# One gather in 64 fetched as single rows on SyncE's queue, in a two-layer graph network

**Profiler page.** The page is one execution under the profiler, slowest core; times in us unless marked ns, Lnnn a source line. Parts: engine busy times, 40 slices in busy tenths (PEclk is TensorE's granted clock), DMA queues, the critical chain, the costliest instruction groups (busy, mean ns, idle before and its releaser), DMA issues.

```text
span 8586.1 us, 80134 instructions
## 1 busy us (share of the span) xinstructions
PE 5341.2 (62%) x15268; PEld 2661.4 (31%) x15268; DVE 3588.2 (42%) x4605; ACT 1768.0 (21%) x2866; POOL 6309.8 (73%) x6572
## 2 busy tenths in 40 slices
PE   6777777777777777777325555555555555555551
PEld 3333333333333333333212222222222222222220
DVE  5544454544444454455623333333333333333333
ACT  2111111111111111111102222222222222222220
POOL 2777777777777777777777777777777777777777
PEclk9999999999999999999855555555555555555555
DMA  2333333333333333333112222222222222222221
GB/s 75 92 90 90 90 91 91 92 90 90 90 90 92 91 92 90 90 90 91 43 42 78 77 80 77 78 77 79 79 77 78 77 79 79 78 77 78 78 79 43
DMA packets 480577, 695.77 MB, mean 81 GB/s; under 512 B 147672, under 2 KB 149364, under 8 KB 480304
## 3 DMA queue, kind: packets, MB, share of 16 engines
q1 hardware_dynamic: 265390, 480.09, 16.5%
q0 software_dynamic: 214592, 215.35, 12.3%
q10 hardware_dynamic: 578, 0.13, 0.0%
HBM read 373.59 MB, written 321.09 MB: 81 GB/s over the span
## 4 chain that ended last, share of the span: by engine, by line
POOL 60%; issue 27%; DMA 5%; PE 5%; DVE 2%; POOLq 1%; ACT 0%; ACTq 0%; DVEq 0%; SPq 0%
POOL got_sb L383 56%; DMA got_sb<-node_table,idx_sb 5%; PE psum L595 3%; POOL agg_sb L396 2%; POOL agg_sb L411 1%; POOL first_rows L404 1%; PE psum L575 0%; POOLq L192 0%; DVE idx_sb L817 0%; PE psum L564 0%; PE psum L591 0%; DMA b2n_row<-in_b2n 0%; DVE msg_sb L838 0%; DVE h_sb L751 0%; DVE sq_sb L753 0%
## 5 line engine op out<-in xcount | busy, mean ns | idle before, releaser
L383 POOL DMA_INDIRECT got_sb<-node_table,idx_sb x6256 | 5921.4, 947 | 2141.8 <-issue 1943.1
L595 PE MATMUL psum<-ident,got_sb 128*128 128x128 f32 x3128 | 870.7, 434 | 2130.6 <-DMA got_sb<-node_table,idx_sb 2130.6
L595 PEld LDWEIGHTS psum<-ident,got_sb 128*128 128x128 f32 x3128 | 559.8, 217 | 2807.7 <-issue 1476.3
L620 PE MATMUL psum<-hid_sb,W2e_sb 128*128 128x512 f32 x782 | 810.6, 1139 | 603.9 <-DVE hid_sb L763 603.9
L951 DVE TENSOR_TENSOR_SCAN held_sb<-psum,held_sb,eT_sb 128x512 f32<-128x512 f32 x390 | 500.1, 1282 | 1039.5 <-ACT eT_sb L523 1039.5
L958 DVE TENSOR_TENSOR hid_sb<-held_sb,psum 128x512 f32<-128x512 f32 x391 | 269.0, 688 | 1357.6 <-PE psum L595 1357.6
L595 PE MATMUL psum<-ident,run_sb 128*128 128x128 f32 x3128 | 829.5, 421 | 2.1 <-DVE run_sb L970 2.1
L616 PE MATMUL psum<-attr_sb,W1e_sb 64*128 64x512 f32 x782 | 809.8, 1137 | 4.9 <-DMA attr_sb<-in_attr_streams 4.9
L718 PE MATMUL psum<-act_sb,W_sb 128*128 128x512 f32 x782 | 748.7, 1061 | 0.1
L468 ACT ACTIVATE rows_sb<-psum 128x512 f32<-128x512 f32 x782 | 459.9, 588 | 1325.3 <-PE psum L595 1325.3
L529 ACT ACTIVATE act_sb<-hid_sb 128x512 f32<-128x512 f32 x391 | 246.0, 629 | 2184.7 <-DVE hid_sb L958 2184.7
(11 more groups left out here) (125 smaller groups left out, 3913.8 us busy)
## 6 DMA issues: line engine op xcount, KB each, us to landing
scan_rows<-rows_sb SPq DMA_DIRECT2D x782, 256.0 KB, 2.3
got_sb<-node_table,idx_sb POOLq DMA_INDIRECT x6256, 2.4
first_rows<-zeros SPq DMA_DIRECT2D x391, 256.0 KB, 2.1
held_in<-first_rows SPq DMA_DIRECT2D x391, 256.0 KB, 2.6
attr_sb<-in_attr_streams SPq DMA_DIRECT2D x391, 128.0 KB, 2.6
seg_sb<-same_row SPq DMA_DIRECT2D x1564, 1.0 KB
node_table<-agg_sb SPq DMA_DIRECT2D x10, 560.0 KB
agg_sb<-scan_rows,last_idx POOLq DMA_INDIRECT x200, 2.8
```

What stands on the lines that cost most here:

```text
L383: pool.indirect_dma_start(got_sb[k][:, (2 * j + s) * D:(2 * j + s + 1) * D], None, table, bass.IndirectOffsetOnAxis(ap=idx_sb[k][:, s * J ...
L595: last = pe.transpose(bank[b][:, j * P:(j + 1) * P], rows(j), ident[:, :])
L620: pe.matmul(bank[1][:, :], W2e_sb[:, :], hid_sb[:, :], start=True, stop=True).then_inc(e_mm, 1)
```

**Old kernel.**

- measured time, median of 3 (range): 8587.62 us (8580.78 to 8588.9)
- the profiled execution: time, span: 8588.22 us, 8586.1 us
- TensorE matmul, weight load: 5341.2 us (62%), 2661.4 us (31%)
- VectorE: 3588.2 us (42%)
- ScalarE: 1768.0 us (21%)
- GpSimd: 6309.8 us (73%)
- chain that ended last: GpSimd 60%, issue 27%, DMA 5%, TensorE 5%, VectorE 2%

**Task.**

```python
h = relu(layernorm(x))                              # layer 0
x_t = mlp2(h, W1n, b1n, W2n, b2n)                   # leaky relu inside
e_t = mlp2(edge_attr, W1e, b1e, W2e, b2e)
agg = segment_sum(x_t[src] * e_t * dp_scale, dst)
x = x + layernorm_affine(h + agg * res_w, gamma, beta)

h = relu(layernorm(x))                              # layer 1
f = concat([h[dst], h[src] - h[dst]])
m = relu(f @ W1 + b1) @ W2 + b2
out = segment_max(m, dst)                           # 0 where a node has no edge
x = x + out
```

**Patch.** In each 16 tiles, tiles 7 and 15 (not tile 7 of the first 16) leave their eighth gather out on GpSimd. Its 128 rows are fetched by SyncE, one transfer for each row, with the row's number read from SBUF into a register; these tiles have buffers of their own (`got_x`). ScalarE issues the transfers that SyncE issued in the loops. The loop bodies hold 16 tiles instead of 2. The node gathers and scatters move 128 rows; `agg_sb`, the index tables and `first_rows` are widened for them.

```diff
+U = 16
+ROWS_PER_LOAD = 32
...
+    FULL, TAIL = ST // U, ST % U
+    X_AT = (U // 2 - 1, U - 1)
...
         def supertiles(eng, body):
-            body(0, 0, 0)
-            body(1, 0, 1)
-            with eng.Fori(1, ST // 2) as i:
-                body(i * 2, i, 0)
-                body(i * 2 + 1, i, 1)
-            body(ST - 1, ST // 2, 0, True)
+            for m in range(U):
+                body(m, m // 2, m % 2, 0, m)
+            with eng.Fori(1, FULL - 1) as i:
+                for m in range(U):
+                    body(i * U + m, i * (U // 2) + m // 2, m % 2, i, m)
+            for t in range(U * (FULL - 1), ST):
+                body(t, t // 2, t % 2, t // U, t % U, t == ST - 1)
+
+        def by_rows(i, m):
+            return m in X_AT and (m == X_AT[1] or since(i, 1))
...
+            def fetch_rows(i, b, table, idx_landed, used, landed, more):
+                sp.wait_ge(idx_landed[b], i * 16 + (16 if b else 0))
                 sp.nop(nofuse=True)
+                if since(i, 1):
+                    sp.wait_ge(used, (i - 1) * U + X_AT[b] + 1)
+                sp.nop(nofuse=True)
+                for q in range(P // ROWS_PER_LOAD):
+                    _, vals = nc.values_load_multi_w_load_instructions(
+                        row_idx[b][0:1, q * ROWS_PER_LOAD:(q + 1) * ROWS_PER_LOAD], engines=[mybir.EngineType.SP],
+                        min_val=0, max_val=N - 1, skip_runtime_bounds_check_because="an edge's source is a node")
+                    for r in range(ROWS_PER_LOAD):
+                        p = q * ROWS_PER_LOAD + r
+                        sp.dma_start(got_x[b][p:p + 1, (HT - 1) * D:HT * D], table[bass.ds(vals[r], 1), :]).then_inc(landed[b][p * 2 // P], 16)
+                if more:
+                    fetch_row_idx(i + 1, b, idx_landed)
...
+                for c in range(HT - 1 if by_rows(i, m) else HT):
+                    j, s = c // 2, c % 2
+                    pool.indirect_dma_start(
+                        gathered_into(k, m)[:, c * D:(c + 1) * D], None, table,
+                        bass.IndirectOffsetOnAxis(ap=idx_sb[k][:, s * J + j:s * J + j + 1].bitcast(U32), axis=0)
+                    ).then_inc(gather_landed(landed, landed_x, k, m), 16)
...
                 pool.indirect_dma_start(first_rows, bass.IndirectOffsetOnAxis(ap=first_idx[:, c:c + 1].bitcast(U32), axis=0),
-                                        first_sb[0:NP, c * D:(c + 1) * D], None).then_inc(scattered, 16)
+                                        first_sb[:, c * D:(c + 1) * D], None).then_inc(scattered, 16)
...
-            def layer0(t, u, k, last=False):
+            def layer0(t, u, k, i, m, last=False):
                 if since(t, 1):
                     rows_copy(t - 1, u + k - 1, 1 - k, back_done, stored, rows_ready)
+                    rows_store(t - 1, 1 - k, scan_rows, stored, rows_ready)
+                    if not last:
+                        load_seg(t + 1, 1 - k, mask_done, seg_in)
+                act.dma_start(tile_rows(first_rows, t), zeros[:, :]).then_inc(zeroed, 16)
                 if not last:
                     edge_mlp(t + 1)
+                    if within(t + 3):
+                        load_attr(t + 3, 1 - k)
...
-            def layer1(t, u, k, last=False):
+            def layer1(t, u, k, i, m, last=False):
...
                     rows_copy(t - 1, u + k - 1, 1 - k, back1_done, stored1, rows1_ready)
+                    rows_store(t - 1, 1 - k, scan_rows1, stored1, rows1_ready)
+                if within(t + 2):
+                    load_seg(t + 2, k, lim_done, seg1_in)
+                    load_held(t + 2, k)
                 if not last:
                     a_copy(t + 1)
```

More of the change, by code:

```diff
@@ L8 @@
 I32 = mybir.dt.int32
+I16 = mybir.dt.int16
 U32 = mybir.dt.uint32
@@ L32, in build @@
 def build(nc, x, src_streams, dst, attr_streams, W1n, b1n, W2n, b2n, W1e, b1e, W2e, b2e,
-          res_w, dp_scale, gamma, beta, W1, b1, W2, b2, out):
+          res_w, dp_scale, gamma, beta, W1, b1, W2, b2, hw_src, out):
     N, D = x.shape
@@ L46, in build @@
     HT = 2 * J
+    FULL, TAIL = ST // U, ST % U
+    X_AT = (U // 2 - 1, U - 1)
+    PLAIN_ODD = [m for m in range(1, U, 2) if m not in X_AT]
+    assert P % ROWS_PER_LOAD == 0 and TAIL <= X_AT[0] and FULL >= 3 and 2 * FULL <= P and N < 2 ** 15
     H_LAST = HC - HT * (ST - 1)
@@ L55, in build @@
     scan_rows1 = nc.dram_tensor("scan_rows1", (2 * SE, D), F32, kind="Internal").ap()
-    first_rows = nc.dram_tensor("first_rows", (2 * SE + N, D), F32, kind="Internal").ap()
+    first_rows = nc.dram_tensor("first_rows", (2 * SE + P * NC, D), F32, kind="Internal").ap()
+    row_table = nc.dram_tensor("row_table", (2 * FULL, P), I16, kind="Internal").ap()
     same_row = nc.dram_tensor("same_row", (E,), BF16, kind="Internal").ap()
@@ L77, in build @@
         h_sb = sb("h_sb", [NP, NC * D])
-        agg_sb = sb("agg_sb", [NP, NC * D])
+        agg_sb = sb("agg_sb", [P, NC * D])
         first_sb = sb("first_sb", [P, NC * D])
@@ L93, in build @@
         iota_i = sb("iota_i", [P, P], I32)
-        node_id_i = sb("node_id_i", [NP, NC], I32)
+        node_id_i = sb("node_id_i", [P, NC], I32)
         hot_hi = sb("hot_hi", [P, HT, NP], BF16)
         hot_lo = sb("hot_lo", [P, HT, NC], BF16)
-        counts = sb("counts", [NP, NC])
-        plan = sb("plan", [NP, 10, NC])
+        counts = sb("counts", [P, NC])
+        plan = sb("plan", [P, 10, NC])
         ends_plan, starts_plan, in1_plan, any_plan, span_plan, coef_plan, low_plan, t0_plan, t1_plan, ones_plan = \
             [plan[:, i, :] for i in range(10)]
[L101 to L104, removed]
+        row_sum = sb("row_sum", [P, 1])
+        before_sb = sb("before_sb", [P, 1])
+        last_idx = sb("last_idx", [P, NC], I32)
+        first_idx = sb("first_idx", [P, NC], I32)
         seam_row = sb("seam_row", [NP, D])
@@ L110, in build @@
         ident = sb("ident", [P, P])
-        before = sb("before", [NP, NP])
+        before = sb("before", [P, P])
         sel01 = sb("sel01", [3, 2, D], BF16)
@@ L130, in build @@
         beta_row = sb("beta_row", [NP, D])
-        scales = sb("scales", [NP, 2])
+        scales = sb("scales", [P, 2])
         idx_sb = [sb(f"idx_sb{i}", [P, HT], I32) for i in range(2)]
         got_sb = [sb(f"got_sb{i}", [P, J * 2 * D]) for i in range(2)]
+        got_x = [sb(f"got_x{i}", [P, J * 2 * D]) for i in range(2)]
+        row_idx = [sb(f"row_idx{i}", [1, P], I16) for i in range(2)]
+        hw_i32 = sb("hw_i32", [2 * FULL, P], I32)
+        hw_i16 = sb("hw_i16", [2 * FULL, P], I16)
         attr_sb = [sb(f"attr_sb{i}", [2 * EA, SC]) for i in range(2)]
@@ L162, in build @@
         zeroed = sem("zeroed")
+        hw_in, hw_cast, hw_stored = sem("hw_in"), sem("hw_cast"), sem("hw_stored")
+        got_x_in, row_idx_in, rows_in = sems("got_x_in"), sems("row_idx_in"), [sems(f"rows_in{b}") for b in range(2)]
         hid_lin = sem("hid_lin")
@@ L176, in build @@
         seg1_in, held_rows_in, got1_in, stored1 = sems("seg1_in"), sems("held_rows_in"), sems("got1_in"), sems("stored1")
+        got1_x_in, row1_idx_in, rows1_in = sems("got1_x_in"), sems("row1_idx_in"), [sems(f"rows1_in{b}") for b in range(2)]
         m01_done, lim_done, aT_done, aT_ready, held_done = [sem(s) for s in ("m01_done", "lim_done", "aT_done", "aT_ready", "held_done")]
@@ L188, in supertiles, with gathered_into, gather_landed, gather_count @@
         def supertiles(eng, body):
-            body(0, 0, 0)
-            body(1, 0, 1)
-            with eng.Fori(1, ST // 2) as i:
-                body(i * 2, i, 0)
-                body(i * 2 + 1, i, 1)
-            body(ST - 1, ST // 2, 0, True)
+            for m in range(U):
[7 more added lines that the diff above has]
+            return m in X_AT and (m == X_AT[1] or since(i, 1))
+        def gathered_into(k, m):
+            return got_x[X_AT.index(m)] if m in X_AT else got_sb[k]
+        def gather_landed(landed, landed_x, k, m):
+            return landed_x[X_AT.index(m)] if m in X_AT else landed[k]
+        def gather_count(u, k, i, m):
+            if m == X_AT[0]:
+                return i * ((HT - 1) * 16) + HT * 16
+            if m == X_AT[1]:
+                return i * ((HT - 1) * 16) + (HT - 1) * 16
+            if k:
+                return i * (len(PLAIN_ODD) * HT * 16) + (PLAIN_ODD.index(m) + 1) * HT * 16
+            return u * (HT * 16) + HT * 16
+        def rows_count(i, m):
+            return i * (P // 2 * 16) + (P // 2 * 16 if m == X_AT[1] else 0)
         def blocks(t, c0, n=CH):
@@ L200, in over_d @@
         def over_d(col, c0):
-            return col[:, c0:c0 + CH].unsqueeze(2).broadcast_to((NP, CH, D))
+            return col[0:NP, c0:c0 + CH].unsqueeze(2).broadcast_to((NP, CH, D))
         def over_c(row, n=CH):
@@ L260, in _ @@
             const(beta_row[:, :], beta.partition_broadcast(NP))
-            const(scales[:, 0:1], res_w.partition_broadcast(NP))
-            const(scales[:, 1:2], dp_scale.partition_broadcast(NP))
```

(123 more changed lines are left out.)

**Forecast.** GpSimd's indirect transfers were taken to bound the edge loops and node transfers. 8588 - 218 (117 gathers, 101 node transfers) = 8370 us, plus 10 us for start and stalls: 8380 us, range 8330 to 8500 us.

**Effect.** Change in run time: +0.42%.

The changed kernel took 8623.88 us (median of 5 runs, 8620.54 to 8630.28) against 8587.81 us before: ratio 1.0042, 95% interval [1.0031, 1.0053]. It is slower by 36 us, where 208 us less had been forecast.

What follows compares the result with a forecast made beforehand.

Steps and rivals of the forecast that it cites:

- GpSimd bounds both edge loops and the node transfers: Both edge loops and node transfers: GpSimd issues one indirect transfer after another, about 1.25 us each; everything else waits for rows.
- 0.45 to 0.58 us a row, so it fits, without much room: Edge loops: SyncE's estimated price per single row, index read and address included, against 0.615 us allowed (128 rows in 78.8 us).
- The strongest way to the slow side that the prediction named: Edge loops: a row costs SyncE 0.75 us, 96 us a group against 78.8, about 9990 us; chance of slower 0.17.
- 94 gathers of 1.25 us, 117 us less: Both edge loops: 47 gathers in each leave GpSimd's path, at 1.25 us each, saving 117 us.
- Node transfers, 101 us less: Between and after the loops: 128 rows instead of 125 bring three hundred transfers to 947 ns each, saving 101 us.
- ScalarE's added issues are hidden: Edge loops: ScalarE's added issues may start the hidden activation 0.3 us later, hidden by TensorE's 0.84 us wait.
- Loop bodies of sixteen tiles may change the few long issue gaps either way: Edge loops: longer bodies might add or remove long issue gaps; 10 us were added for start and stalls.

**Why the prediction was wrong.**

The main cause: SyncE can't issue a group of 128 single rows, which stand for one gather, in the time in which GpSimd makes the 63 other gathers. A group took 84.9 us, against 63 x 1.25 = 78.8 us. SyncE starts with a lead (its first group was out at 232 us, while tile 15 is gathered at about 300 us), loses 6 us of it with each group, and from about 1660 us on it paces the first loop. In the second loop its rows start about 80 us ahead of the gathers (4404 against 4483 us), it waits once, 86.8 us, for a buffer, and has lost its lead again by about 6150 us. GpSimd then stood still for 296 us in all. With three of four reads of row numbers left out, and with them the computation of these rows' addresses, but with all row transfers kept, the kernel took 8316.12 us instead of 8623.88 us: the overrun costs 308 us, more than all that the change gains. (The two times were taken beside different runs of the kernel before, 8582.50 and 8587.81 us, so the 308 us are known to some 5 us.) With rows for one gather in 128 instead of 64, at the full cost of each, it took 8371.03 us.

Point by point:

- **"GpSimd bounds both edge loops and the node transfers."** Right before the change. The mistake was to let it stand after the change: a second engine with a budget of its own took over, and the chain of waits went from 60% GpSimd to 71% SyncE's issues.
- **"0.45 to 0.58 us a row, so it fits, without much room" in 0.615 us.** This is the step that failed. It took 0.37 us for the issue of a row and left 0.08 to 0.21 us for reading the row's number and forming its address. A row cost 84.9 / 128 = 0.66 us. The read alone took 0.22 us (7.07 us for 32) and the address about 0.08 us (0.41 us from row to row with it, 0.33 us without it, seen in the run that used most addresses again): 0.30 us for the two. The last 0.03 us of a row lie between the runs of 32 and at the end of a group. The issue without its address, 0.33 us, was not sized too low, but its row was misread: the 0.73 us of two issues in the profile before run from the start of the one to the end of the other, so with 0.27 us for the second (the median of its line) their starts lie 0.46 us apart, an address included. No row of the profile before showed a read of a value into a register, so the estimate had no support, and with a room of only 6% it deserved a larger chance of failing than 0.17. The strongest way to the slow side that the prediction named, a row too dear for SyncE, was the one that happened, at 0.66 us instead of 0.75. The Trainium skill ("Runtime: NRT & Kernel Launch", section "Instruction fetch mechanics") gives about 200 ns a register for such a load, even in bulk, which it tells of loads from HBM. The trace agrees, with 221 ns for numbers that lie in SBUF; by the skill's figure 32 numbers would be an estimated 6.4 us.
- **94 gathers of 1.25 us, 117 us less.** About right in size: with the single rows taken out and GpSimd gathering everything the kernel took 8424.75 us, and with the rows fetched by a SyncE that keeps up 8316.12 us, so 109 us.
- **Node transfers, 101 us less.** The direction was right, the size was not. Widened alone they gave 63 us (8580.76 to 8517.58 us). The means were used as if all three hundreds would reach the 947 ns of the loop's gathers; they came to 1168, 1062 and 1023 ns. The means hold long ones: in the changed kernel the gathers behind the loops have a median of 944 ns, like the loop's, and a longest of 1925 ns. Before, their median was 1201 ns and their longest 2647 ns. The gathers between the loops stay dearer even in the median (1102 ns, before 1202), and the scatters came to 969 ns (before 1180). The Trainium skill ("DMA: Bandwidth & Descriptors", section "Why a DMA increments its semaphore by 16 and not by 1") says that a transfer runs on the largest number of engines, up to 16, that divides the slowest dimension of both its sides; worked out from that, 125 rows would get 5 engines and 128 rows 16. How many were used no run here shows, nor whether GpSimd's time for a transfer hangs on it.
- **ScalarE's added issues are hidden.** Right: that change alone, in the kernel before, gave a ratio of 1.0003 [0.9993, 1.0012].
- **"Loop bodies of sixteen tiles may change the few long issue gaps either way", for which 10 us were added.** GpSimd had a gap of about 2 us instead of 0.3 us once in every 112 gathers; these gaps vanished, and this was worth about 93 us (8517.58 us with the wide node transfers alone, 8424.75 us with all of the change but the single rows). The traces agree: before its 6,256 gathers of the loops GpSimd stood idle for 1943.1 + 54.5 us in the kernel before and for 1824.3 + 82.3 us with all of the change but the single rows, 91 us less. What removed them isn't settled: 16-tile bodies on GpSimd alone, the wide transfers alone and ScalarE's issues alone each left them there. The bodies of the other engines, the separate buffers for two tiles in 16, and combinations were not tried.

The terms 63 (node transfers), 93 (gaps), 109 (gathers) and 308 us (overrun) are differences of successive runs, so they add up to the measured time by themselves and their sum proves nothing. A sum from traces does not depend on that: 8588 - 64 (node transfers, by the table of stages) - 91 (gaps) - 117 (gathers) + 296 (stalls) = 8612 us, 12 us under the measured 8623.88 us. Without the overrun the change would have gained 266 us, more than the 218 us of the forecast's terms, but that is luck: the two forecast terms gave 63 + 109 = 172 us, and the vanished gaps, which the forecast had left open either way, gave the rest. An overrun of 6 us in 78.8 (8%) on SyncE's queue took all of it back.

**What to carry to other kernels.**

When work is moved from the engine that sets the tempo to an idle one, write the idle one's budget down for a whole period (here 78.8 us for 128 rows), with every instruction that feeds the transfer in it, and first of all the read of a value from SBUF into a register; if a price isn't in the trace, give the failure a large share, or move half as much (with all else of the change the same, one gather in 128 was 212 us faster than before, one in 64 was 36 us slower). A small overrun is hidden as long as the buffers and a head start last, and then it is paid in every period. A wait that the profile puts down to a small copy can stem from a transfer three steps back: follow it to the engine that never pauses, here SyncE.

**What the runs showed of the hardware that was not expected.**

- Reading 32 numbers from SBUF into SyncE's registers takes 7.07 us (median of 376), 0.22 us for each, about as long as the transfer instruction itself (225 ns).
- From row to row SyncE took 0.41 us with the row's address formed and 0.33 us without, one transfer of 256 B each.
- The kernel before had a gap of about 2.0 us on GpSimd once in about 142 us, at 112 gathers' distance; in the changed kernel there is none, and the three parts tried alone left it as it was. Its origin is open.
- TensorE's granted clock was no part of the result. The page's clock row, in tenths of full speed, of the kernel with ScalarE's issues alone (as of the kernel before) and of the kernel with GpSimd's 16-tile body alone:

```profile
PEclk9999999999999999999855555555555555555555
```

```profile
PEclk9655555555555555555555555555555555555555
```

The first ran layer 0 at the upper of the two levels, 2.4 GHz, the second nearly all of it at 1.2 GHz; these executions took 8583.50 and 8579.09 us. The changed kernel has the low clock in layer 0 as well, and so has the kernel with one read of row numbers in four, with the same clock row:

```profile
PEclk9755555555555555555555555555555555555555
```

That one took 8316.12 us, so the low clock isn't what made the changed kernel slower.
